# VectorE's attention work cut into smaller pieces and reordered, Newton roots for two blocks, expert weight splits and convolution diagonals moved

## What was changed

Chunk means, tables, bias additions to `res` and `xn`, and the squares, sums and value placement of blocks 2 and 3 become several events each, at other steps. The head roots of blocks 2 and 3 leave ScalarE (where they ran at step 32 with a table load before and after) and are made on VectorE by a seed on the bits and three Newton steps each; the key split of block 2 moves from step 33.5 to 28.2 and 30.4. The low parts of the experts' up weights go from GpSimd to VectorE, between units of the last chain. The tap diagonals, which stood on VectorE right after the last OT, go behind the low part of the down weights; TensorE's products of them and its filler products move accordingly. SyncE loads four row numbers to registers before it waits for the scatter. Four auxiliary units get other first steps or gaps.

```diff
--- before.py
+++ after.py
-        SCORE_FROM = {12: 140, 13: 145, 14: 149, 15: 153}
+        SCORE_FROM = {12: 140, 13: 145, 14: 150, 15: 153}
...
-            + [(36, 4, "KV", 0, ("KEYS", 2), 0), (35, 6, "GMAT", 0, ("KV", 0), 1), (41, 6, "G0", 0, ("KV", 0), 1),
+            + [(36, 4, "KV", 0, ("KEYS", 2), 0), (35, 6, "GMAT", 0, ("KV", 0), 2), (41, 6, "G0", 0, ("KV", 0), 2),
...
-            + [(112, 1, "COUNT", 0, ("LOGITS", NB - 2), 14), (149, 1, "BIAS", 0, ("QUERIES", (NB - 1, NKV - 1)), 3)]
+            + [(112, 1, "COUNT", 0, ("LOGITS", NB - 2), 14), (156, 1, "BIAS", 0, ("QUERIES", (NB - 1, NKV - 1)), 3)]
...
+            first_row = lambda t: sp.value_load(rows_i[0:1, t:t + 1], min_val=0, max_val=ROWS - P)
+            ahead = [first_row(t) for t in range(2 * GROUP)]
             sp.wait_ge(s_scat, 16 * NT)
             for t in range(SLOTS):
-                r = sp.value_load(rows_i[0:1, t:t + 1], min_val=0, max_val=ROWS - P)
+                r = ahead[t] if t < 2 * GROUP else first_row(t)
...
-                if part:
-                    for n, (w, hi, lo) in enumerate(W1SPLIT):
-                        pool.wait_ge(s_whi, n + 1)
-                        pool.tensor_tensor(lo, w, hi, ALU.subtract).then_inc(s_wspg, 1)
...
-                if k == ROOT_AT:
-                    act.wait_ge(s_ssq, NB)
-                    act.activation(rr[:, 2:4], ssq[:, 2:4], ACT.Sqrt, bias=RMS_EPS, scale=1.0 / QD).then_inc(s_qksd, 1)
...
-            pe.wait_ge(s_diag, 1)
-            for m in range(MI):
-                pe.matmul(ps[:, 6 + m, :], tri[:, P - 1:P].broadcast_to([P, P]),
-                          cdiag[:, m].rearrange("p k j -> p (k j)"), start=True, stop=True).then_inc(s_taprow, 1)
...
+            kept_busy(0, 12)
             pe.wait_ge(s_exp_t, 1)
             for i in range(TPB):
                 pe.wait_ge(s_pace, i + 1)
                 kept_busy(0, 4)
-            kept_busy(0, 16)
+            kept_busy(0, 8)
+            pe.wait_ge(s_diag, 1)
+            for m in range(MI):
+                pe.matmul(ps[:, 6 + m, :], tri[:, P - 1:P].broadcast_to([P, P]),
+                          cdiag[:, m].rearrange("p k j -> p (k j)"), start=True, stop=True).then_inc(s_taprow, 1)
+            kept_busy(0, 12)
             slots_transposed(0)
-            pe.wait_ge(s_wsp, 1)
-            pe.wait_ge(s_wspg, 2)
+            pe.wait_ge(s_wsp, 3)
...
+            def keys_split(b, pieces=range(2)):
                 flat = rot.rearrange("p i h d -> p (i h) d")
-                step.alone(dve.reciprocal(ssq[:, b], rr[:, b]))
-                step.alone(dve.tensor_tensor(flat, flat, over(ssq[:, b], QD), ALU.mult))
+                if 0 in pieces:
+                    if b < 2:
+                        step.alone(dve.reciprocal(ssq[:, b], rr[:, b]))
+                    inverse_ = (ssq if b < 2 else rr)[:, b]
+                    step.alone(dve.tensor_tensor(flat, flat, over(inverse_, QD), ALU.mult))
+                if 1 not in pieces:
+                    return
...
-            def chunks_averaged():
-                dve.wait_ge(s_xnTc, NB)
-                step.mark(dve.tensor_reduce(summT[:, 1:NC],
-                                            xnT[:, 1:1 + CHUNK * (NC - 1)].rearrange("p (c t) -> p c t", t=CHUNK),
-                                            X_AXIS, ALU.add))
-                step.mark(dve.tensor_copy(summT[:, 0:1], xnT[:, 0:1]))
-                step.settle()
-                dve.tensor_scalar(summT[:, 1:NC], summT[:, 1:NC], 1.0 / CHUNK, None, ALU.mult).then_inc(s_summ, 1)
-
-            def tables_filled():
+            def chunks_averaged(q):
+                lo, hi = max(1, q * NC // NB), (q + 1) * NC // NB
+                if not q:
+                    dve.wait_ge(s_xnTc, NB)
+                    step.mark(dve.tensor_copy(summT[:, 0:1], xnT[:, 0:1]))
+                first = 1 + CHUNK * (lo - 1)
+                step.mark(dve.tensor_reduce(summT[:, lo:hi], xnT[:, first:first + CHUNK * (hi - lo)].rearrange(
+                    "p (c t) -> p c t", t=CHUNK), X_AXIS, ALU.add))
+                if q == NB - 1:
+                    step.settle()
+                    dve.tensor_scalar(summT[:, 1:NC], summT[:, 1:NC], 1.0 / CHUNK, None, ALU.mult).then_inc(s_summ, 1)
+
+            def head_roots(b, piece):
+                v, y, y_bits, t = ssq[:, b], rr[:, b], rr[:, b].bitcast(I32), r2[:, 18560:18640]
+                if piece == 0:
+                    step.alone(dve.tensor_scalar(v, v, 1.0 / QD, RMS_EPS, ALU.mult, ALU.add))
+                    step.alone(dve.tensor_scalar(y_bits, v.bitcast(I32), -0.5, float(0x5f3759df), ALU.mult, ALU.add))
+                else:
+                    step.alone(dve.tensor_tensor(t, y, y, ALU.mult))
+                    step.alone(dve.scalar_tensor_tensor(t, t, -0.5, v, ALU.mult, ALU.mult))
+                    step.alone(dve.scalar_tensor_tensor(y, t, 1.5, y, ALU.add, ALU.mult))
+
+            def tables_filled(piece):
...
-            keys_split_at, split_at, rotated_at = {1: 2.5, 2: ROOT_AT + 1.5}, {}, {}
-            for b in (1, 2, 3):
-                if b > 1:
-                    rotated_at[b] = max(split_at[b - 1] + 1, aux_end("QKV", (b, 1)) + 2.5)
-                if b == 3:
-                    keys_split_at[b] = max(rotated_at[b] + 2, aux_end("KEYS", 2)) + 0.6
-                split_at[b] = max(aux_end("QUERIES", (b - 1, NKV - 1)) + 0.5, keys_split_at[b] + 0.2)
+
+            rotated_at = {b: [aux_end("QKV", (b, 1)) + 2.6 + 2 * h for h in range(2)] for b in (2,)}
+            rotated_at[3] = [40.2, 41.3]
+            roots_at = {2: [21.4, 24.4, 25.2, 26.5], 3: [42.2 + 0.9 * n for n in range(4)]}
+            keys_split_at = {1: (2.5, 2.5), 2: (28.2, 30.4), 3: (aux_end("KEYS", 2) + 12.3, aux_end("KEYS", 2) + 13.3)}
+            split_at = {b: max(aux_end("QUERIES", (b - 1, NKV - 1)) + 0.5, keys_split_at[b][1] + 0.2) for b in (1, 2, 3)}
...
+            def up_weights_low(n):
+                w, hi, lo = W1SPLIT[n]
+                dve.wait_ge(s_whi, n + 1)
+                dve.tensor_tensor(lo, w, hi, ALU.subtract).then_inc(s_wsp, 1)
...
-                            + [(aux_end("QKV", (b, 1)) + 1, 4, b) for b in (2, 3)]
-                            + [(keys_split_at[b], 4.8, b) for b in (1, 2, 3)] + [(split_at[b], 5, b) for b in (1, 2, 3)]
-                            + [(rotated_at[b] + 2 * half, 4.5, (b, half))
+                            + [(at, 4, (b, n)) for b, steps in ((2, (18.3, 19.2, 20.2)), (3, (33.4, 35.4, 37.4))) for n, at in enumerate(steps)]
+                            + [(keys_split_at[b][n], 4.8, (b, n)) for b in (1, 2, 3) for n in range(2)]
+                            + [(roots_at[b][n], 4.7, (b, n)) for b in (2, 3) for n in range(4)]
+                            + [(split_at[b], 5, b) for b in (1, 2, 3)]
+                            + [(rotated_at[b][half], 4.5, (b, half))
                                for b in (2, 3) for half in range(2)]
-                            + [(at, 6, n) for n, at in enumerate((32, 35))] + [(k, 7, b) for k, b in TANH_AT.items()]
+                            + [(at, 6, n) for n, at in enumerate((46.2, 47.2, 49.2, 50.2, 51.2, 53.2, 54.3, 55.3))] + [(k, 7, b) for k, b in TANH_AT.items()]
                             + [(mean_at + at, 10, n) for n, at in enumerate((0.1, 0.7, 1.2, 1.7))]
                             + [(routed_at + 4.3, 10, 4), (routed_at + 6.3, 10, 5)]
                             + [(routed_at + 7.8 + 0.8 * q, 11, q) for q in range((NT - TPB) // 2)]
                             + [(aux_end("COUNT", 0) + 1.3 + at, 14, at) for at in range(2)]
-                            + [(aux_end("BIAS", 0) + at, 12, q) for q, at in enumerate((-0.7, 0.8, 1.8))]
-                            + [(aux_end("OT", NB - 1) + 0.5, 13, 0)]
-                            + [(16.5, 8, 0), (47, 9, 0)])
+                            + [(aux_end("BIAS", 0) + at, 12, q) for q, at in enumerate((-4.4, 0.8, 1.8))]
+                            + [(aux_end("OT", NB - 1) + 0.2, 13, 0), (aux_end("GATE", NB - 1) + 0.5, 13, 1)]
+                            + [(at, 8, q) for q, at in enumerate((4.4, 6.4, 10.4, 12.4))] + [(56.3, 9, 0), (57.3, 9, 1)])
...
+                    b, piece = n
+                    if piece == 0:
+                        dve.wait_ge(s_qkvc, TPB * (b + 1))
+                        qk = qkv[:, b % 2, :, 0:160].rearrange("p i (d h) -> p i d h", d=QD)
+                        dve.tensor_tensor(sq, qk, qk, ALU.mult).then_inc(s_sq, 1)
+                    elif piece == 1:
+                        dve.wait_ge(s_sq, b + 1)
+                        squares_summed(b)
+                    else:
+                        dve.wait_ge(s_ssq, b + 1)
+                        values_placed(b)
...
-                    if n == 0:
-                        step.alone(dve.tensor_tensor(res, res, along(bo0_bc, NT), ALU.add))
+                    blk = slice(TPB * (n % NB), TPB * (n % NB) + TPB)
+                    if n < NB:
```

(48 more changed lines are left out.)

## The program it belongs to

```python
# summary attention of layer 0: 32 means of 64 tokens, k and v from them, q from x
summary = ((end_sum - prev_sum) / jnp.maximum(lengths, 1.0)).astype(x.dtype)
...
# grouped attention
q = rmsnorm(apply_rope(q, cos, sin), qn_w)
k = rmsnorm(apply_rope(k, cos, sin), kn_w)
scores = jnp.einsum('bthd,bshd->bhts', q, k) / np.sqrt(HD)
attn = jax.nn.softmax(jnp.where(causal, scores, -jnp.inf), axis=-1)
out = jnp.einsum('bhts,bshd->bthd', attn, v)
gate = jax.nn.sigmoid(out @ Wg + bg)
x = x + (out * gate).reshape(batch, seq, DIM) @ Wo + bo
# experts
h2 = rmsnorm(x, ln2_w)
top1 = jnp.argmax(h2 @ Wr + br, axis=-1)
u = jnp.einsum('td,edf->tef', xt, W1) + b1
act = u[..., :HID] * jax.nn.sigmoid(u[..., HID:])
y = (jnp.einsum('teh,ehd->ted', act, W2) + b2)[top1]
```

## Where the time went without the edit

| what | before |
|---|---|
| time, median of 3 (lowest to highest) | 724.0 us (723.33 to 726.88) |
| the profiled execution: its time, its span | 728.04 us, 726.2 us |
| TensorE busy | 642.5 us (88%) |
| ScalarE busy | 463.1 us (64%) |
| VectorE busy | 396.4 us (55%) |
| GpSimd busy | 199.5 us (27%) |
| mean granted clock of TensorE | 0.934 |
| issuing of the first loads of rows by expert: from the end of the scatter to the load | 395.02 to 397.20 us |

### One profiled run, no edit

One profiled execution on the slowest core, in us unless ns is written; L12 is line 12 of the kernel. 1 busy time (PEld: TensorE's weight loads), 2 busy tenths in 40 slices (PEclk: granted clock), 3 DMA queues, 4 the chain that ended last, 5 costly groups with the idle time before them and its releaser, 6 DMA issues.

```text
span 726.2 us, 11843 instructions
## 1 busy us (share of the span) xinstructions
PE 642.5 (88%) x4150; PEld 372.3 (51%) x4150; DVE 396.4 (55%) x1032; ACT 463.1 (64%) x666; POOL 199.5 (27%) x215
## 2 busy tenths in 40 slices
PE   4598987999999999999957788868988999999997
PEld 3233324333333343333323567546866878788776
DVE  7863764213345343675475454355547676576753
ACT  2366884598999988998831444514555656656663
POOL 2084542215221041204542000171101322222331
PEclk9887997699999999999989799979889999999999
DMA  6120002002422121120360211110000000000000
GB/s 201 30 69 12 2 1 60 1 1 66 144 78 86 73 88 59 23 96 4 102 193 23 61 46 30 28 46 12 1 0 1 0 2 15 1 16 1 1 16 14
DMA packets 31962, 30.94 MB, mean 43 GB/s; under 512 B 6912, under 2 KB 21920, under 8 KB 31904
## 3 DMA queue, kind: packets, MB, share of 16 engines
q1 hardware_dynamic: 30880, 28.09, 12.3%
q0 software_dynamic: 1024, 2.10, 0.9%
HBM read 13.43 MB, written 12.81 MB: 36 GB/s over the span
## 4 chain that ended last, share of the span: by engine, by line
PE 60%; DVE 18%; ACT 10%; issue 9%; DMA 2%; POOL 1%; SPq 0%; DVEq 0%; ACTq 0%; POOLq 0%
PE ps L1192 17%; PE ps L1174 8%; PE ps L89 4%; PE ps L91 4%; PE ps L90 4%; PE ps L1472 2%; PE ps L1251 2%; DVE r L2218 2%; ACT r L893 2%; PE ps L1136 1%; PE ps L1240 1%; DVE r L2197 1%; PE ps L1325 1%; PE ps L1223 1%; ACT r L1048 1%
## 5 line engine op out<-in xcount | busy, mean ns | idle before, releaser
L893 ACT ACTIVATE r<-ps 128x1024 f32<-128x1024 f32 (+3 forms) x320 | 262.2, 908 | 54.2 <-PE ps L1174 52.9
L792 POOL TENSOR_TENSOR r<-r,consts 128x256 f32<-128x256 f32 x128 | 100.1, 802 | 235.7 <-ACT r L893 235.4
L1192 PE MATMUL ps<-r 128*32 128x512 f32 (+3 forms) x1280 | 160.0, 574 | 3.5 <-DVE r L1801 2.0
L1174 PE MATMUL ps<-r2r 32*128 32x512 f32 (+3 forms) x640 | 89.1, 478 | 5.1 <-ACT r L893 4.7
L1174 PEld LDWEIGHTS ps<-r2r 32*128 32x128 f32 x640 | 37.6, 189 | 51.2 <-ACT r L893 29.3
L833 POOL TENSOR_TENSOR r<-r 128x512 f32<-128x512 f32 x16 | 23.6, 1475 | 142.8 <-ACT r L1063 142.8
L1192 PEld LDWEIGHTS ps<-r 128*32 128x32 f32 x1280 | 25.8, 110 | 39.0 <-issue 25.3
L91 PE MATMUL ps<-r2r 128*128 128x512 f32 x112 | 45.7, 408 | 0.0
L811 POOL DMA_INDIRECT r<-expert_rows,r x16 | 18.0, 1127 | 80.8 <-DMA expert_rows<-r 76.2
L90 PE MATMUL ps<-r2r 128*128 128x512 f32 (+1 forms) x96 | 37.9, 395 | 0.0
L1063 ACT ACTIVATE r<-r 128x512 f32<-128x512 f32 x16 | 10.1, 632 | 34.4 <-DVE r L2218 34.4
(11 more groups left out here) (378 smaller groups left out, 1362.2 us busy)
## 6 DMA issues: line engine op xcount, KB each, us to landing
rows_by_expert<-r SPq DMA_DIRECT2D x34, 256.0 KB, 2.0
r2r<-r2r SPq DMA_DIRECT2D x60, 64.0 KB, 2.0
r<-in_f_W SPq DMA_DIRECT2D x1, 2048.0 KB, 8.4
r<-rows_by_expert SPq DMA_DIRECT2D x23, 64.0 KB, 1.8
expert_rows<-r SPq DMA_DIRECT2D x11, 128.0 KB, 1.8
res<-in_x SPq DMA_DIRECT2D x4, 256.0 KB, 4.2
r<-in_g_h1T SPq DMA_DIRECT2D x1, 1024.0 KB, 5.7
r<-in_g_h2T SPq DMA_DIRECT2D x1, 1024.0 KB, 7.9
```

The lines of the kernel that those rows point to most:

```text
L792: pool.tensor_tensor(blk, blk, along(tri, 2), ALU.mult).then_inc(s_msk, 1)
L893: act.activation(probs[:, n % PBUFS, :, off:TB], ps[:, b:b + 2, off:TB], ACT.Exp).then_inc(s_exp, 1)
L1174: m = pe.matmul(ps[:, 2 * (n % SBUFS) + h, off:TB], kst[32 * j:32 * j + 32, g, P * kt:P * kt + P], qst[32 * j:32 * j + 32, g, qb * TB + of ...
L1192: m = pe.matmul(ps[32 * j:32 * j + 32, 6, off:TB], vp[:, kt, g, :], probs[:, (2 * v + j // 2) % PBUFS, j % 2, off:TB], start=(v == FIRST[r ...
```

## Expected

TensorE was taken to bound the attention, busy nearly throughout 140 to 360 us, with losses before and behind it from VectorE's fixed order. Terms 6 + 1 + 3 + 6 + 3 - 1 = 18 us gave 706 us, range 697 to 714.

## On the chip

The edit saved 3.3% of the run time.

| | before | after | ratio (95% interval) |
|---|---|---|---|
| first comparison, median | 725.39 us | 702.31 us | 0.9674 (0.9603 to 0.9746) |
| second comparison, another chip, 7 runs of the kernel after | 727.33 us | 696.16 us | 0.9572 (0.9517 to 0.9627) |

The change makes the kernel 23 to 31 us faster. The profiled execution of the kernel after took 700.57 us. Four lines of its page: the span, the busy time of each engine, and in 40 slices of 17.5 us TensorE's busy share and its clock, in tenths.

A forecast was written before the change was run, and what follows sets the result against it.

The forecast's parts named there:

- The chain: Behind the attention: two splits of about 2.3 us replace 8.47 us of diagonals, output projection read 6 us earlier.
- Register loads ahead of the scatter's end: Behind the output projection, at the scatter: loading row numbers early saves about 1 us of 2.2.
- 100 to 140 us: Attention stretch: early VectorE roots and moved additions save 3 us idle and 6 of roughly 9.5 us low-clock cost.
- The reason given for the 3.10 us wait: Before KV: key split 2 behind the long bias addition makes the key transposes and then KV wait 3.10 us.
- Roots from ScalarE to VectorE: Attention, 100 to 140 us: removes table loads that idle TensorE; Newton steps add some 4 us VectorE work, 1 us lost.
- Chunk means in pieces: At 69 us: takes away the 1.72 us wait and part of the low clock behind it, 3 us gained.
- The rival: Whole kernel: clock low as long, new waits of about 7 us, end at 724 to 727 us; within 0.5% had 0.03.

## Review

### Why the prediction was right within its range and wrong in its parts

Forecast were 706 us in 697 to 714, a gain of 18 us. Measured were 702.31 us, a gain of 23 us, and 696.16 us in the second comparison, a gain of 31 us and just under the range. The stretches below run between the copies that VectorE makes of TensorE's accumulator, eight in the attention. The main cause of the gain is that VectorE no longer does the second half of block 3's rotation and its key split ahead of reading the query transposes of block 2. Before, TensorE waited 3.10 us there and then ran at a clock of 0.50 until about 140 us; the stretch from the third to the fourth copy fell from 47.4 to 30.3 us. The new kernel was also run with block 3's rotation, key split and squares at their old places, and with its roots earlier as they then must be. It took 714.27 us against 696.16, and that stretch 41.8 us against 28.8, 13.0 us more, with a wait of 3.12 us at the same read and a clock of 0.50 behind it. The second cause is the chain behind the attention, 6.5 us up to the read of the output projection. The change from table loads to Newton steps about cancels itself.

- **The chain, 6 us forecast.** Right as told: two splits of 2.28 us each around the gate in place of 8.47 us of diagonals, and 6.5 us from the last accumulator copy to the read of the output projection, also with these edits alone in the old kernel. In whole kernels they were worth 9.3 us (696.16 against 705.43 us). The trace of the change shows 4.8 us less behind the first expert rows too. The five kernels profiled with the new chain took 321.2 to 322.4 us for that stretch, the five without 320.5 to 327.2, so part of this may be the chain's; it was not isolated.
- **Register loads ahead of the scatter's end, 1 us forecast.** Nothing arrived. The load is issued sooner, but TensorE's filler and the diagonals' products now end later: issue to first transposes took 4.2 us, before 2.9, and the stretch from the output projection to the transposes grew by 0.3 us. The step missed that the filler is a fixed amount of work and does not end with the wait.
- **100 to 140 us, 3 us of idle time and 6 of low clock forecast.** This is the term that was mis-sized: 17.1 us from the third to the fourth copy. The prediction took 6 of about 9.5 us back from the clock; the clock stayed up altogether in 120 to 140 us. By the runs that put one thing back, the order of block 3 is worth 13.0 us of this stretch and the table loads 4.2 to 5.7.
- **The reason given for the 3.10 us wait** (the key split of block 2 behind the long bias addition) **was wrong.** The split of block 2 had ended at 103.4 us. Moving the two additions alone left the wait and the clock of 0.50 and measured 725.41 us against 729.2. The long addition did hold up the read of the key transposes, for which TensorE waited 1.26 us at 111.84 us, but not KV, the key and value projections of the chunk attention. The lines between 111 and 118 us name block 3, and the prediction did not read them.
- **Roots from ScalarE to VectorE: table loads as a cause of the idle time, and 1 us forecast as the price of the Newton steps.** The loads were a cause, but the price was too small. With the roots back on ScalarE the kernel took 699.05 us against 696.16, within the noise. The wait behind the table loads came back, 3.48 us long, and the third to the fourth copy took 34.5 us, against 28.8 to 30.3 in the four profiles with Newton steps and block 3 late. But the second to the third copy took 27.9 us against 30.2 to 33.9, with a wait of 0.63 us where the Newton kernels have 1.81 us or so near 80 us. So the Newton steps, with the earlier key split of block 2 that they allow, cost 2.3 to 6.1 us in one stretch and gave back about as much in the next.
- **Chunk means in pieces, 3 us forecast.** The wait of 1.72 us at 69 us is gone. The first step of the attention to the second copy fell from 34.4 to 32.9 us, 1.5 us, and that with a worse start: the clock of the profiled run was 0.50 from 32 to 48 us, where the run before had 0.75 to 1.00. In three profiles of the new attention with a mean clock of 0.79 to 0.89 in these 16 us it took 29.8 to 32.1 us, so with like starts 2.3 to 4.6 us were gained; no run isolated the chunk means.
- **The rival** (low clock as long as before, new waits) did not come in the whole, but did in a part: with block 3 moved alone, in one piece, the low clock came back at 144 us behind a new wait of 2.19 us, and the kernel took 722.82 us against 729.2.

That the forecast came within 4 us of the first median owes something to luck and to a wide range. Its largest term was half its size and had the wrong reason, and the register loads and the Newton steps, both priced too kindly, hid part of what was missing.

The Trainium skill, "TensorE: Matmul & The Clock Gate", section "What's actually happening", says that the throttled state is the default and that activity releases it. The traces agree in that the clock was 0.50 behind the wait of 3.10 us of the old kernel, and behind those of 2.19, 3.12 and 3.48 us that the partial kernels showed. They also show a slow return: in the old kernel TensorE was busy 19.12 us of the 20 from 120 to 140 us and the clock stayed at 0.50; it was 1.00 again from 144 us.

### What to carry to other kernels

On an engine that runs its list strictly in order, ask of each piece of side work which read stands behind it and who waits for that read; two timeline lines between wait and releaser tell it, and the length of a piece does not. Move such work in pieces, with the reads between them: moved whole it only moves the wait. Filler ahead of data is work of a fixed length, so shorten it when the data are made to come sooner.

### What the runs showed that I had not expected

A wait can cost several times its length. A wait of 3.12 us at the read of the query transposes, put back into the new kernel, came with a stretch that was 13.0 us longer, and 2.19 us ahead of the fourth accumulator copy was followed by a clock near 0.50 from 144 to 156 us. It is not the same in every run. A first Newton piece and a piece of rotation ahead of a read made TensorE wait 1.81 to 1.83 us near 80 us in five profiles. In four of them the clock fell with it, in three to 0.50 over the next 4 us or more and in one to 0.67. In the fifth, of the kernel with the new attention and the old chain, TensorE was busy only 2.19 of 4 us and the clock stayed at 1.00:

```profile
76.00:80.00 4.00, 2.19 (x23) 0.95 (x26) 3.68 (x10) 0.72 (x3) 3.14 (x5) 1.00 0.01 2
80.00:84.00 4.00, 3.91 (x36) 1.56 (x28) 3.25 (x9) 4.00 (x5) 1.00 (x2) 1.00 0.00 0
```

This may be one reason why runs of one kernel spread by over 1% (that kernel took 701.27 to 710.79 us on one chip); no run isolated it.

The diagonals were not slow, they were shut out. Instructions of the diagonals' line in the kernel before (all eight, then the first alone) and after (durations in ns: min/median/max, then the start of the first and the last):

```profile
L1776 DVE TENSOR_SCALAR r<-consts,row x8: 274/274/4532, 366.6 to 374.8; 128x128 f32<-128x128 f32 x8
L1776 DVE TENSOR_SCALAR r<-consts,row x1: 2840/2840/2840, 366.6 to 366.6; 128x128 f32<-128x128 f32 x1
```

```profile
L1793 DVE TENSOR_SCALAR r<-consts,row x8: 275/276/357, 369.9 to 371.2; 128x128 f32<-128x128 f32 x8
```

Before, six took about 274 ns, the first 2840 ns and the second 4532 ns. GpSimd's two splits stood beside them:

```profile
364.90 8.96 POOL L799 TENSOR_TENSOR r2r<-r,r1r 128x2048 fp32r<-128x2048 f32 x2 [6.62 <-ACT r1r L882]
```

```profile
L799 POOL TENSOR_TENSOR r2r<-r,r1r x2: 4492/4502/4512, 364.9 to 369.4; 128x2048 fp32r<-128x2048 f32 x2
```

The first diagonal ended at 369.5 us and the first split at 369.4; the second diagonal, begun at 369.4, ended with the second split at 373.9. In all five kernels profiled with GpSimd's splits there the eight diagonals took 8.47 or 8.48 us, in the five without 1.64 or 1.65.

The Trainium skill, "SBUF — State Buffer", section "SBUF: two separate sides", says that VectorE and GpSimd share a pair of ports as an exclusive lock for a whole instruction, and that the other engine then fully blocks; it says this of VectorE's instructions in a two-port mode or with two SBUF inputs. The trace agrees with the lock: the loss is in two instructions (one of 4532 and one of 2840 ns) and not spread over the eight. Which of the two conditions the diagonals meet, no run here shows.
